# Twelve fills of the weight table move from SyncE's queue to GpSimd's

**Trace summary.** How to read it: one execution, slowest core, us unless ns; L and a number is a source line. 1 busy time by engine, 2 the same in 40 slices (tenths; PEclk the granted TensorE clock), 3 DMA queues, 4 the chain that set the end, 5 groups by cost and what they waited for, 6 DMA issues and landing times.

```text
span 1535.0 us, 24294 instructions
## 1 busy us (share of the span) xinstructions
PE 1411.9 (92%) x9556; PEld 828.5 (54%) x9556; DVE 944.6 (62%) x1416; ACT 568.6 (37%) x1022; POOL 392.4 (26%) x209
## 2 busy tenths in 40 slices
PE   6977999999999995799999999994998999999998
PEld 3543699933333332555555444453544777777776
DVE  5634799877777773952040224337113999999996
ACT  5101588843333343400110021115002656565654
POOL 0000004454555544553445555303000000000000
PEclk9989999999999997699999999996999999999999
DMA  8999991111111113012121111307003877667750
GB/s 226 294 317 349 340 297 19 4 3 2 2 3 2 2 3 90 1 3 44 42 56 2 2 2 2 97 1 175 32 0 97 192 157 162 158 160 171 185 118 21
DMA packets 103930, 147.14 MB, mean 96 GB/s; under 512 B 72984, under 2 KB 73614, under 8 KB 101296
## 3 DMA queue, kind: packets, MB, share of 16 engines
q1 hardware_dynamic: 32911, 144.35, 34.1%
q0 software_dynamic: 70720, 1.06, 4.6%
q10 hardware_dynamic: 195, 0.27, 0.1%
HBM read 86.24 MB, written 59.05 MB: 95 GB/s over the span
## 4 chain that ended last, share of the span: by engine, by line
PE 77%; DVE 8%; DMA 7%; ACT 3%; issue 2%; SPq 1%; PEld 0%; PEldq 0%; ACTq 0%; DVEq 0%
PE ps L386 14%; PE ps L455 13%; PE ps L756 8%; DMA mem<-edge_keys_row 6%; PE ps L1469 6%; PE ps L1499 6%; PE ps L849 6%; PE ps L837 5%; PE ps L1484 5%; PE ps L1195 4%; PE ps L861 3%; PE ps L1523 2%; DVE mem L185 1%; DVE mem L615 1%; DVE mem L973 1%
## 5 line engine op out<-in xcount | busy, mean ns | idle before, releaser
L654 POOL DMA_INDIRECT edge_weights<-mem x170 | 363.1, 2136 | 597.4 <-DMA edge_weights<-mem 597.2
L386 PE MATMUL ps<-mem 128*128 128x417 f32 (+2 forms) x816 | 322.2, 556 | 4.3 <-DMA mem<-in_wk 2.3
L386 PEld LDWEIGHTS ps<-mem 128*128 128x128 f32 (+1 forms) x816 | 159.1, 197 | 158.9 <-issue 156.2
L455 PE MATMUL ps<-mem 125*128 125x417 bf16 (+1 forms) x1080 | 203.1, 349 | 4.4 <-DVE mem L1204 1.7
L1600 DVE SCALAR_TENSOR_TENSOR mem<-mem 125x1250 f32<-125x1250 f32 x80 | 194.8, 2443 | 12.4 <-ACT mem L1549 10.4
L455 PEld LDWEIGHTS ps<-mem 125*128 125x128 bf16 x1080 | 104.9, 97 | 102.7 <-issue 7.6
L1549 ACT ACTIVATE mem<-mem 125x1250 f32<-125x1250 f32 x80 | 107.5, 1343 | 124.4 <-DVE mem L1588 124.3
L933 ACT ACTIVATE mem<-ps 125x834 f32<-125x834 f32 (+1 forms) x120 | 98.6, 864 | 137.1 <-PE ps L837 137.1
L973 DVE TENSOR_TENSOR mem<-mem 125x834 f32<-125x834 f32 (+1 forms) x120 | 123.3, 1028 | 4.1
L756 PE MATMUL ps<-mem 125*125 125x125 bf16 x2100 | 123.8, 221 | 0.3 <-ACT mem L722 0.3
L756 PEld LDWEIGHTS ps<-mem 125*125 125x125 bf16 x2100 | 123.1, 138 | 1.6 <-ACT mem L722 0.6
(11 more groups left out here) (150 smaller groups left out, 1246.2 us busy)
## 6 DMA issues: line engine op xcount, KB each, us to landing
edge_weights<-mem SPq DMA_DIRECT2D x12, 4072.0 KB, 36.4
mem<-edge_weights SPq DMA_DIRECT2D x10, 4375.0 KB
mem<-edge_keys_row SPq DMA_DIRECT2D x10, 1062.5 KB, 23.6
mem<-edge_weights SPq DMA_DIRECT2D x10, 507.8 KB
mem<-in_x SPq DMA_DIRECT2D x10, 448.0 KB
edge_masks<-mem SPq DMA_DIRECT2D x10, 305.2 KB
mem<-edge_masks SPq DMA_DIRECT2D x10, 273.4 KB
edge_weights<-mem POOLq DMA_INDIRECT x170, 3.7
```

The source lines that it names most:

```text
L386: last = nc.tensor.matmul(bank(u)[:, 0:right.shape[-1]], left, right, start=(j == 0), stop=(j == len(pairs) - 1))
L455: last = nc.tensor.matmul(ps[:, u % 8, 0:cn], left, cpart(counts[:, i, c0:c0 + cn]), start=(n == 0 and i == 0), stop=(n == len(passes) - 1 ...
L654: pool.indirect_dma_start(table, bass.IndirectOffsetOnAxis(ap=widx[:, t:t + 1], axis=0), wsum[:, t, :], None, compute_op=ALU.add).then_inc ...
```

**Starting point.**

- time, median of 3 runs: 1538.16 us (1536.19 to 1540.13)
- time of the profiled execution: 1536.76 us
- its span: 1535.0 us
- PE / DVE / ACT / POOL busy: 92% / 62% / 37% / 26%
- chain that ended last, DMA's share: 7%, of which 6% loads of the key rows (mem<-edge_keys_row)
- 0 to 31 us: DMA engines' busy share, GB/s: 0.84, 226
- 60 to 90 / 90 to 120 / 120 to 151 us: granted PE clock: 0.94 / 0.82 / 0.90
- the same stretches: DMA GB/s: 333 / 316 / 348
- scatters of GpSimd, first and last start: 228.0 and 991.4 us
- first load of the weights from the table (L1318): 1037.5 us

**Task.**

```python
edge_index = jnp.stack([src, dst])
h = jnp.maximum(_layernorm(x, axis=-1), 0.0)
x = x + L0(h, edge_index, ...)          # edge attention, batch norm
h = jnp.maximum(_layernorm(x, axis=-1), 0.0)
x = x + L1(h, edge_index, ...)          # two SAGE convolutions
h = jnp.maximum(_layernorm(x, axis=-1), 0.0)
x = x + L2(h, edge_index, ...)          # GCN, batch norm, gelu
h = jnp.maximum(_layernorm(x, axis=-1), 0.0)
x = x + L3(h, edge_index, edge_attr_8, ...)
# L3, per edge e and head h:
logits = jnp.einsum('ehd,ehd->eh', q[rows] * scale, k[cols]) + att_bias
p = jnp.exp(logits - row_max[rows])
att = p / segment_sum(p, rows)[rows]
y = segment_sum(att[:, :, None] * v[cols], rows)
```

**Change tried.** All twelve fills are issued by GpSimd, in its own stream, behind its constants at the start of the program and ahead of its scatters. SyncE issues no fill any more; its loads of the key rows follow each other with nothing between them. The waits of the readers (`s_fill`) and the fills' sizes stay as they were.

```diff
-        EARLY_FILLS = [2, 3, 4, 5, 6, 7]
         def zero_table(sp, j):
             each = FILLS // FILL_DMAS
             if j == 0:
                 sp.wait_ge(s_zero, 1)
             ...
                 sp.dma_start(rows[:, n % 2, :, :].rearrange("p a b -> p (a b)"), flat.to_broadcast([128, BATCH * B])).then_inc(s_rows[n % 2], 16)
-                if n in EARLY_FILLS:
-                    zero_table(sp, EARLY_FILLS.index(n))
...
-        def count_sync(sp):
-            for j in range(len(EARLY_FILLS), FILL_DMAS):
-                zero_table(sp, j)
+        def qkv0_gpsimd(pool):
+            for j in range(FILL_DMAS):
+                zero_table(pool, j)
...
                 qkv0_sync(sp)
-                count_sync(sp)
                 bn0_sync(sp)
...
                 ln0_gpsimd(pool)
+                qkv0_gpsimd(pool)
                 count_gpsimd(pool)
```

**Forecast.** Key row loads bound the end of qkv0 before, TensorE's own work after: 44 + 109 + 3 = 156 us until the counting instead of 172.86, 17 us less, so 1521 us, range 1498 to 1551.

**Outcome.** Run time went up by 5.5%.

The change makes the kernel slower: 1624.13 us (median of 4 runs, 1620.13 to 1624.89) against 1537.26 us before, a ratio of 1.0546 with a 95% interval of 1.0527 to 1.0566. The profiled execution has a span of 1622.1 us, 87.1 us more than before. (The 1537.26 us are the three runs of the table ahead, 1538.16 us, with a fourth run added. Seven more runs of the kernel before, taken beside the experiments, gave 1538.7 us. The ratios are the record's estimates over all runs; the two medians alone give 1.0565 here.)

A forecast was written before the change was run, and what follows sets the result against it.

The forecast's parts named there:

- What bounded the stage before: End of qkv0: key row loads of 1.06 MB, each behind a 4.07 MB fill; 91 us in three waits.
- TensorE's own work of 109 us, and 3 us more until the counting: TensorE in qkv0: 272 matmuls at 8.64/24 us each, 98 us, and ten sums, 11 us; then 3 us.
- The price at the start: Start of qkv0, first fills against loads of x, edges and wk: at half the bandwidth, wk at about 44 us.
- What sets the start: Start of qkv0: the products' wait for wk, 25.12 us before, put at about 44 us.
- GpSimd needs 16 us to issue a fill: GpSimd's fills, by 1.99 us for a scatter's 125 rows: 196 us in all, scatters beginning by about 205 us.
- The strongest way to the other side: Start of qkv0: fills' 4 KB pieces take two thirds of bandwidth or more; counting begins at about 185 us, 1550 us.

**Why the prediction was wrong.**

The cause of the 87 us is that the fills, 50 MB, were queued before the loads of the start had been served: 39.56 MB of them passed before the key row, which the first batch needs, was saved, 109.6 us later than before. With the same fills in the same GpSimd queue, but held until the key row was saved, the kernel took 1504.68 us, against 1624.13 us with all of them at the start and about 1538 us before. The moment of the fills decides; in that run GpSimd's queue by itself did no harm.

Point by point:

- *What bounded the stage before*: by the prediction the loads of the key rows, each behind a fill in SyncE's queue. Right. With the fills out of that queue and held until the key row was saved, TensorE was busy without a gap from 60 to 120 us at a granted clock of 1.00 (before 0.94, then 0.82, with waits) and the counting of edges began at 141.95 us instead of 172.86.
- *TensorE's own work of 109 us, and 3 us more until the counting*: nearly right. In that same run it was 116.8 us from the first product (25.16 us) to the counting. The 5 us above 112 are the last 64 matmuls of the products, 512 columns wide: 10.54 us for 24 of them where the estimate took 8.64.
- *The price at the start*: this is the step that failed. The prediction gave the loads half of the bandwidth, and with it wk (the weights of the first product) at 44 us. It let the products begin at 89.49 us, and until then 6.05 MB had passed in SyncE's queue for 22.86 MB of fills, 21%. Between 40 and 56 us the two queues took turns, 540 packets of fills and 539 of loads; but a packet of the fills had 7.9 KB and one of the loads 1.95 KB, so that the loads got 20% of the bytes. From 16 to 32 us they got 3% (0.18 MB of 5.36) and from 95 to 140 us 4% (0.56 MB of 15.35), with fewer packets than the fills in both, 219 against 653 and 764 against 1878.
- *What sets the start*: the prediction priced wk alone. The key row is saved by the last DMA of SyncE's opening sequence, behind all weights and parameters, and its waiting was not in the sum. The key row was saved at 141.00 us instead of 31.44, and TensorE, already fed with wk, stood idle 51.35 us more for the keys. This saving, not wk, is on the chain that ended last; it alone is 109.6 us later, of which 22 us come back because the keys no longer queue behind fills.
- *GpSimd needs 16 us to issue a fill*: wrong by a factor of 18. The prediction's figure was scaled up from a scatter of 125 rows (1.99 us), and a plain fill took 0.885 us. All twelve were in the queue by 14.9 us, so nothing paced them. The conclusion that the scatters begin by 205 us and end no later than before fell with it: they begin at 253.6 us instead of 228.0, because they wait for the edge indices, and the last starts at 1078.4 us instead of 991.4. But they still end ahead of the first load of their results (1124.3 us), and the part from the counting on is no longer than before (1361.7 us against 1362.1), so this cost nothing of its own.
- *The strongest way to the other side*: the prediction named small pieces of loads against larger ones of fills, which is the right mechanism, and sized it too small, with 4 KB for a fill's turn and wk and keys at 65 to 75 us, for 1550 us. In GpSimd's queue the fills' 4072 byte pieces went two to a packet, and the keys were saved 51.5 us after wk had landed, not with it.

Two more kernels, of one run each, show that it is what passes ahead of the loads that counts. With two of the twelve fills at the start (8.3 MB, 24.5 us of the engines at 340 GB/s) and ten after the saving the kernel took 1533.24 us, 28.6 us more than with all twelve after it, and counting began 26 us later. With the fills from the start but each issued only when the one before had landed it took 1547.18 us: between the first two fills the loads had the engines nearly for themselves and passed 975 packets in 8 us, and 12.51 MB of fills had passed when the key row was saved, 38.2 us later than with none ahead.

That the turns go by packets and not by bytes is also what a kernel says whose fills had pieces half as long: 4889 packets of fills passed before the key row was saved, against 5001 with whole pieces, but 29.00 MB against 39.56. Its packets of 6108 bytes took as long as those of 8144 (305 and 311 ns), and it took 1615.43 us. It is no clean test, as GpSimd issued only seven of these fills at the start and the other five after 141 us.

The turns bear out a rule of the Trainium skill, DMA: Bandwidth & Descriptors, section Queues, rings and completion order: each DMA engine goes round the queues that have work for it, packet by packet. The trace agrees between 40 and 56 us, with 540 against 539 packets; what the bytes then do follows from the packets' sizes. It also fits that the loads of the keys did not hold TensorE up beside the fills, once these were held back: their packets have 8500 bytes, those of the fills 8144.

Why the loads passed only 219 packets against 653 between 16 and 32 us is not settled by a run. It is the stretch in which SyncE's queue held the edge arrays, of 125 and 85 partitions. The Trainium skill, same page, section Why a DMA increments its semaphore by 16 and not by 1, says that such a copy is spread over the largest number of engines up to 16 that divides its slowest dimension on both sides, which by an estimate from that rule is 5 for both. Loads on 5 of 16 engines, in turns there, would pass about 5/16 of 653, or 204 packets. The 219 seen agree with that, but the traces do not tell the engines apart, and a kernel with those arrays split over 16 was not tried. The 764 packets against 1878 between 95 and 140 us, where the key row of 85 partitions was saved, are open in the same way.

**What to carry to other kernels.**

As this case has it, a bulk transfer that nobody needs soon should be held by a semaphore until the loads of the start have landed, whatever queue it goes to; another queue takes it out of the way of what stands behind it in its old one, and at once puts it against everything else in flight. When two queues share the DMA engines, reckon with equal turns of packets and not with equal bytes, and look in the profile for the packets' sizes (MB over packets of each queue). In two stretches here the loads got fewer turns than that, so the reckoning can come out too kind to them. Price the last DMA of the opening sequence, not only the one that the first matmul waits for.

**What the runs showed of the hardware.**

- The same fills, with pieces of 4072 bytes, went one piece to a packet from SyncE's queue and two to a packet (8144 bytes) from GpSimd's. By the counts of the two pages SyncE's queue had 12,480 packets more with the fills (32911 - 20431) and GpSimd's 6,336 more with them (77056 - 70720), for the same 50 MB. With pieces of 2036 bytes GpSimd's packets had three pieces, 6108 bytes.
- A fill costs GpSimd 0.885 us to issue, and 1.15 us with pieces half as long. Twelve fills of 1024 pieces went out without a stop; of fills with 2048 pieces GpSimd issued seven and stood until 141.15 us, when 29 MB had passed. What it waited for the trace does not name.
- SyncE's issue of wv, of 1 MB, lasted 3.72 us before and 30.25 us with the fills in the way. In these two traces crowded DMA engines show as long issue instructions of the queue's owner, well before any wait for data.
- Between 120 and 151 us of the changed kernel TensorE did nothing and its granted clock was 0.50, the lower level of 1.2 GHz. The first sum after it took 1.96 us instead of 1.11.
